# The neighbour's row at a layer's start: from a halo buffer into its place in the image

### What is the reference?

```python
y = jax.nn.relu(x)
y = lax.conv_general_dilated(y, dw_kernel, (1, 1), padding='SAME', feature_group_count=C) + dw_bias
y = lax.conv_general_dilated(y, pw_kernel, (1, 1), padding='SAME') + pw_bias
inv = gamma * lax.rsqrt(moving_var + 0.001)
y = y * inv + (beta - moving_mean * inv)
```

### Which lines change?

The halo buffer goes. GpSimd and the DMA queue wait until the predecessor's last depthwise of a slot is done; then GpSimd zeroes the near row in the image where the band lies at the image's edge, and the DMA copies the neighbour's row into the other partitions. Each slot has a semaphore of its own for the copy. TensorE and VectorE wait for it at the slot's first operation of the layer and read the near row as any other.

```diff
-        halo = sb("halo", [PARTITIONS, GROUPS, W + 2])
...
+        def near_ready(eng, l, g):
+            if l == 0:
+                return
+            eng.wait_ge(near_copied[g], 16 * l)
+            zeroed = [1, 2] if HALO_ROW[l] == "below" else [0, 2]
+            if g in zeroed:
+                eng.wait_ge(near_zeroed, 2 * (l - 1) + zeroed.index(g) + 1)
...
-                sp.wait_ge(out_written, GROUPS * STRIPS * (l - 1) + GROUPS)
-                sp.wait_ge(dw_done, GROUPS * STRIPS * (l - 1) + GROUPS)
                 sp.wait_ge(borders_ready, 1)
-                for over, over_part, under, under_part in BELOW:
+                for over, over_part, under, under_part in BELOW if HALO_ROW[l] == "below" else (BELOW[1], BELOW[0], BELOW[2]):
                     if HALO_ROW[l] == "below":
-                        sp.dma_start(halo[over_part, over, 1:1 + W],
-                                     edge_row(under, slot_out(l - 1, 0), under_part)).then_inc(near_copied, 16)
+                        sp.wait_ge(dw_done, GROUPS * (STRIPS * l - 1) + over + 1)
+                        sp.dma_start(edge_row(over, slot_in(l, BAND), over_part),
+                                     edge_row(under, slot_out(l - 1, 0), under_part)).then_inc(near_copied[over], 16)
...
                 for g in range(GROUPS):
                     pool.wait_ge(dw_done, GROUPS * (STRIPS * l - 1) + g + 1)
+                    for slot, first, end in edges:
+                        if slot == g:
+                            pool.wait_ge(diag_ready, GROUPS * l + g)
+                            nc.gpsimd.memset(img[first:end, g, at:at + W], 0.0).then_inc(near_zeroed, 1)
+                            zeroed += 1
+                            pool.wait_ge(near_zeroed, zeroed)
                     diagonals(l, g)
...
-                if not any(in_halo(l, row + r * SUBS) for r in range(SUB_ROWS)):
-                    return nc.tensor.matmul(to, weights, row_pair(part, l, g, row, dx), start=start, stop=stop)
-                for r in range(SUB_ROWS):
-                    y = row + r * SUBS
-                    src = halo[part, g, dx:dx + W] if in_halo(l, y) else window(part, l, g, y, 1, dx)[:, 0, :]
-                    last = nc.tensor.matmul(to[:, r * W:(r + 1) * W], weights, src, start=(start and r == 0), stop=stop)
-                return last
+                return nc.tensor.matmul(to, weights, row_pair(part, l, g, row, dx), start=start, stop=stop)
...
                 if starts_layer(t):
                     pe.wait_ge(diag_ready, GROUPS * l + g + 1)
-                    if l > 0:
-                        pe.wait_ge(near_copied, 16 * GROUPS * l)
-                    if l > 1:
-                        pe.wait_ge(halo_zeroed, 2 * (l - 1))
+                    near_ready(pe, l, g)
...
                 if k == 0:
                     input_ready(dve, t, g)
+                    if starts_layer(t):
+                        near_ready(dve, l, g)
                     dve.wait_ge(zv_begun, GROUPS * t + g + 1)
...
-                first, rows = 0, ROWS
-                edges = [r for r in range(ROWS) if in_halo(l, row + r)]
-                if edges:
-                    dve.wait_ge(near_copied, 16 * GROUPS * l)
-                    if l > 1:
-                        dve.wait_ge(halo_zeroed, 2 * (l - 1))
-                    add(t, g, (dy, dx), edges[0], 1, halo[:, g:g + 1, dx:dx + W], zv_partial)
-                    partial[0] += 1
-                    first, rows = (1 if edges[0] == 0 else 0), ROWS - 1
-                if last and edges:
-                    dve.wait_ge(zv_partial, partial[0])
-                add(t, g, (dy, dx), first, rows, window(slice(0, PARTITIONS), l, g, row + first, rows, dx),
-                    zv_ready if last else zv_partial)
+                add(t, g, (dy, dx), window(slice(0, PARTITIONS), l, g, row, ROWS, dx), zv_ready if last else zv_partial)
```

More of the change, by code:

```diff
@@ L104, in conv_stack @@
         out_written = sem("out_written")
-        halo_zeroed = sem("halo_zeroed")
-        near_copied = sem("near_copied")
+        near_zeroed = sem("near_zeroed")
+        near_copied = [sem(f"near_copied{g}") for g in range(GROUPS)]
         far_copied = sem("far_copied")
@@ L132, in slot_out, with near_row @@
             return row + (1 if l % 2 == 0 else 2)
-        def in_halo(l, row):
-            return (row == BAND and HALO_ROW[l] == "below") or (row == -1 and HALO_ROW[l] == "above")
+        def near_row(l):
+            return BAND if HALO_ROW[l] == "below" else -1
         def image(part, g, dx):
@@ L229, in _ @@
             for l in range(1, LAYERS):
-                sp.wait_ge(out_written, GROUPS * STRIPS * (l - 1) + GROUPS)
-                sp.wait_ge(dw_done, GROUPS * STRIPS * (l - 1) + GROUPS)
                 sp.wait_ge(borders_ready, 1)
-                for over, over_part, under, under_part in BELOW:
+                for over, over_part, under, under_part in BELOW if HALO_ROW[l] == "below" else (BELOW[1], BELOW[0], BELOW[2]):
                     if HALO_ROW[l] == "below":
-                        sp.dma_start(halo[over_part, over, 1:1 + W],
-                                     edge_row(under, slot_out(l - 1, 0), under_part)).then_inc(near_copied, 16)
-                    else:
-                        sp.dma_start(halo[under_part, under, 1:1 + W],
-                                     edge_row(over, slot_out(l - 1, BAND - 1), over_part)).then_inc(near_copied, 16)
+                        sp.wait_ge(dw_done, GROUPS * (STRIPS * l - 1) + over + 1)
+                        sp.dma_start(edge_row(over, slot_in(l, BAND), over_part),
+                                     edge_row(under, slot_out(l - 1, 0), under_part)).then_inc(near_copied[over], 16)
+                    else:
+                        sp.wait_ge(dw_done, GROUPS * (STRIPS * l - 1) + under + 1)
+                        sp.dma_start(edge_row(under, slot_in(l, -1), under_part),
+                                     edge_row(over, slot_out(l - 1, BAND - 1), over_part)).then_inc(near_copied[under], 16)
                 sp.wait_ge(out_written, GROUPS * STRIPS * l)
@@ L278, in _ @@
                 diagonals(0, g)
-            nc.gpsimd.memset(img[:, :, 0:PITCH + 1], 0.0)
-            nc.gpsimd.memset(halo[:, :, :], 0.0).then_inc(borders_ready, 1)
+            nc.gpsimd.memset(img[:, :, 0:PITCH + 1], 0.0).then_inc(borders_ready, 1)
+            zeroed = 0
             for l in range(1, LAYERS):
-                if l > 1:
[L284 to L293, removed]
+                edges = ([(1, 2 * GROUP, PARTITIONS), (2, 3 * GROUP, PARTITIONS)] if HALO_ROW[l] == "below"
+                         else [(0, 0, 2 * GROUP), (2, 0, GROUP)])
+                at = slot_in(l, near_row(l)) * PITCH + 1
                 for g in range(GROUPS):
                     pool.wait_ge(dw_done, GROUPS * (STRIPS * l - 1) + g + 1)
+                    for slot, first, end in edges:
[4 more added lines that the diff above has]
+                            pool.wait_ge(near_zeroed, zeroed)
                     diagonals(l, g)
@@ L543, in taps_of, with add @@
                 return [(0, 1)] + [(dx, how) for dx, how in outer] + [(2, 1)]
-            def add(t, g, tap, first, rows, src, sem):
-                to = zv[:, (GROUPS * t + g) % ZV_SLOTS, first:first + rows, :]
+            def add(t, g, tap, src, sem):
+                to = zv[:, (GROUPS * t + g) % ZV_SLOTS, :, :]
                 nc.vector.scalar_tensor_tensor(out=to, in0=src, scalar=tap_weight(layer(t), g, tap), in1=to,
```

### What does the profiler show before the change?

How to read it: one execution, slowest core, us unless ns; L and a number is a source line. 1 busy time by engine, 2 the same in 40 slices (tenths; PEclk the granted TensorE clock), 3 DMA queues, 4 the chain that set the end, 5 groups by cost and what they waited for, 6 DMA issues and landing times.

```text
span 697.3 us, 32669 instructions; the slowest of 8 cores (694.2 to 697.3 us)
## 1 busy us (share of the span) xinstructions
PE 649.1 (93%) x15744; PEld 304.5 (44%) x15744; DVE 575.8 (83%) x396; ACT 465.5 (67%) x269; POOL 11.6 (2%) x22
## 2 busy tenths in 40 slices
PE   3869999999997999999999799999999799999995
PEld 1324444445452444444444254444545244454442
DVE  4999999995299999999279999999729999899930
ACT  3776887776755576766585486676675557776744
POOL 1000000001000000000100000000100000000000
PEclk9989999999998999999999999999999899999998
DMA  7832343300000000000000000000000122233336
GB/s 209 297 109 108 110 153 117 123 3 4 3 19 2 18 3 3 4 4 3 3 18 4 2 19 3 3 4 3 3 4 18 56 104 113 113 144 122 121 150 212
DMA packets 8915, 43.73 MB, mean 63 GB/s; under 512 B 1040, under 2 KB 3408, under 8 KB 8400
## 3 DMA queue, kind: packets, MB, share of 16 engines
q1 hardware_dynamic: 8640, 41.54, 17.1%
q10 hardware_dynamic: 144, 0.11, 0.1%
HBM read 20.74 MB, written 19.35 MB: 58 GB/s over the span
## 4 chain that ended last, share of the span: by engine, by line
PE 73%; DVE 17%; issue 4%; ACT 3%; DMA 1%; ACTq 0%; DVEq 0%
PE ps L320 38%; PE ps L404 25%; DVE zv L547 13%; PE ps L329 11%; DVE zv L574 4%; ACT zv L442 1%; DMA img<-x_dram 1%; ACT img L470 1%; ACT z L455 1%; DVE img L534 0%; DMA small<-small_dram 0%; ACTq L67 0%; DVEq L587 0%; ACTq L460 0%; DVEq L556 0%
## 5 line engine op out<-in xcount | busy, mean ns | idle before, releaser
L547 DVE SCALAR_TENSOR_TENSOR zv<-img,small,zv 128x1792 f32<-128x1792 f32 (+1 forms) x176 | 357.3, 2066 | 65.3 <-ACT zv L442 64.5
L320 PE MATMUL ps<-img,diag 32*64 32x448 f32 (+1 forms) x7424 | 356.8, 548 | 17.9 <-DVE img L534 11.8
L455 ACT ACTIVATE z<-ps 128x1792 f32<-128x1792 f32 x84 | 139.8, 1665 | 170.7 <-PE ps L329 146.6
L320 PEld LDWEIGHTS ps<-img,diag 32*64 32x64 f32 (+1 forms) x7424 | 140.3, 124 | 217.3 <-issue 190.8
L404 PE MATMUL ps<-z,pw_bn 32*32 32x448 f32 (+1 forms) x5376 | 233.4, 541 | 0.4 <-issue 0.4
L574 DVE SCALAR_TENSOR_TENSOR zv<-img,small,zv 128x896 f32<-128x896 f32 x192 | 212.9, 1151 | 1.0
L442 ACT ACTIVATE zv<-img,small 128x1792 f32<-128x1792 f32 x84 | 157.4, 1874 | 27.7 <-PE ps L329 15.5
L470 ACT ACTIVATE img<-ps,bias,scale 128x1792 f32<-128x1792 f32 (+1 forms) x85 | 155.2, 1827 | 24.0 <-PE ps L404 24.0
L404 PEld LDWEIGHTS ps<-z,pw_bn 32*32 32x32 f32 (+1 forms) x5376 | 111.7, 117 | 103.9 <-issue 80.5
L329 PE MATMUL ps<-zv,small 32*32 32x448 f32 x2688 | 125.3, 563 | 21.2 <-DVE zv L547 20.9
L329 PEld LDWEIGHTS ps<-zv,small 32*32 32x32 f32 x2688 | 48.6, 104 | 59.3 <-issue 35.9
(11 more groups left out here) (19 smaller groups left out, 4.9 us busy)
## 6 DMA issues: line engine op xcount, KB each, us to landing
out_dram<-img SPq DMA_DIRECT2D x20, 900.0 KB, 4.1
img<-x_dram SPq DMA_DIRECT2D x18, 900.0 KB, 6.0
img<-x_dram SPq DMA_DIRECT2D x3, 1125.0 KB, 11.2
out_dram<-img SPq DMA_DIRECT2D x4, 225.0 KB, 4.8
pw_bn<-pw_dram SPq DMA_DIRECT2D x1, 576.0 KB, 16.0
halo<-img SPq DMA_DIRECT2D x3, 112.0 KB, 2.0
img<-img SPq DMA_DIRECT2D x3, 112.0 KB, 2.0
halo<-img SPq DMA_DIRECT2D x3, 84.0 KB, 3.8
```

Of the source, the lines that this page charges most:

```text
L320: return nc.tensor.matmul(to, weights, row_pair(part, l, g, row, dx), start=start, stop=stop)
L455: nc.scalar.activation(z[:, q % Z_SLOTS, :, :], ps[m % 2][:, :, 0:BLK], ACT.Copy).then_inc(z_ready, 1)
L547: nc.vector.scalar_tensor_tensor(out=to, in0=src, scalar=tap_weight(layer(t), g, tap), in1=to, op0=ALU.mult, op1=ALU.add).then_inc(sem, 1)
```

### How fast was the old version?

| what | value |
|---|---|
| median of 3 runs | 698.62 us |
| the profiled execution | 699.23 us, span 697.3 us |
| TensorE busy (matmul) | 649.1 us, 93% |
| VectorE busy | 575.8 us, 83% |
| ScalarE busy | 465.5 us, 67% |
| GpSimd busy | 11.6 us, 2% |
| chain that ended last | PE 73%, DVE 17%, issue 4%, ACT 3%, DMA 1% |

### What was predicted before the run?

VectorE's taps were taken to set the pace at the start of layers 1 to 3. Removing eleven halo operations at 0.452 + 0.03 - 0.23 = 0.25 us each saves 2.8 us, giving 695.8 us, range 693.3 to 698.0 us.

### Did it help?

Change in run time: -0.19%.

The changed kernel takes 696.72 us (median of 13 runs) against 698.21 us for the kernel before (13 runs). The ratio is 0.9981, 95% interval 0.9972 to 0.999: 1.3 us faster (698.21 x 0.0019), between 0.7 and 2.0 us. One run of each kernel took far longer (753.91 and 773.52 us, the latter with four cores at a mean clock of 0.83) and is left out of the ratio. The profiled execution of the changed kernel took 696.28 us with a span of 694.1 us. It and the one of before (699.23 us) are single executions; the difference of the two spans is not the measurement.

What follows compares the result with a forecast made beforehand.

Steps and rivals of the forecast that it cites:

- VectorE is on the path at the layer starts, and TensorE waits: Start of layers 1 to 3: VectorE's taps run without pause from 187.05 us; TensorE merges only sums VectorE has finished.
- Counting nothing for TensorE's unsplit matmuls: TensorE's outer taps get shorter but it waits for VectorE's sum: counted nothing, at most a microsecond more per layer.
- the later copy and the zeroing end before anybody asks: Slot 2's copy leaves at 178.39 us, lands by 185.2 us; VectorE's first taps start at 187.05 us or later.
- the rival: Later copies and zeroing delay VectorE's first tap some 2.5 us at three layer starts: 703.3 us; no separate chance given.
- each of eleven halo operations is worth 0.25 us, 2.8 us in all: VectorE, layers 1 to 3: dropping each saves 0.452 + 0.03 us, the wider operation costs 0.23 us; three, five, three operations.

### Why was the prediction right in its direction and too large in its size?

**The cause.** The changed kernel is 1.3 us faster (ratio 0.9981, 0.9972 to 0.999) because VectorE, which sets the pace for some 34 us at the start of layers 1 to 3, no longer does the neighbour's row as an operation of its own. With that split alone put back, undisturbed cores (those whose mean granted clock stayed above 0.96, while others on the same chips spent long stretches at 0.81) took 694.7 us, against 694.4 us for the kernel before; with only TensorE's split put back they took 692.2 us and kept the gain; with both back, so that only the place and time of the copy differ, 694.5 us. The stretch from VectorE's first tap of a layer to the merge (TensorE adding VectorE's sum to its own) where TensorE takes over is 34.20, 34.08 and 34.19 us before and 33.43 us in each layer after. This is shown for undisturbed cores.

**The forecast time and the gain.** 695.8 us was forecast, a gain of 2.8 us on 698.62 us, and 696.72 us measured, a gain of 1.3 us. The stated range of 693.3 to 698.0 us took in anything from 5.3 to 0.6 us gained, so that 696.72 us lies in it says little for the size.

**That VectorE is on the path at the layer starts, and TensorE waits.** Right. At the start of layer 1 the unsplit matmuls took 35.71 us of TensorE's time where the split ones took 37.75 us, and it only waited 2.03 us longer; VectorE's stretch was 33.43 us with either. Counting nothing for TensorE's unsplit matmuls was right for undisturbed cores. On the chips with long stretches at 0.81 the kernels with unsplit matmuls had medians of 760.4 to 783.0 us against 733.5 to 736.4 us for the others; the prediction had nothing on this, and the cause is open.

**That the later copy and the zeroing end before anybody asks.** Right. The kernel with both splits back, but with the late copy, took what the kernel before takes. The last copy of layer 1 left at 178.1 us and landed at most 3.6 us later, 5 us ahead of VectorE's first tap at 186.76 us. The zeroing takes 0.28 us, VectorE's first tap came 8.70 us behind the start of the old layer's last pointwise, against 8.67 us before, and the rival, a delay of some 2.5 us at each of three layer starts that would raise the time to 703.3 us, did not show; no row stood behind its 2.5 us, and the runs show 0.03 to 0.05 us.

**That each of eleven halo operations is worth 0.25 us, 2.8 us in all.** This is the step that missed. It took the price of layer 1, where a semaphore wait stands between the one-row and the wide operation, for all eleven. Layers 1 and 3 gave what was said, 0.76 us of VectorE's stretch for three operations each. Layer 2 gave 0.65 us for five and not 1.25 us: there the two pieces are not chained, the wide one starts 0.37 us behind the start of a one-row operation that lasts 0.45 us, and joining them saves only 0.13 us. A kernel with the split and a wait behind every one-row operation showed it: layer 2's stretch grew from 34.08 to 34.70 us, to the 0.25 us each that the prediction had assumed. The source told the two cases apart (the wait is taken only for a slot's last tap) and the prediction passed over it. Less 0.03 to 0.05 us by which VectorE's first tap starts later, the path became 2.06 us shorter.

**What is left between 2.06 and 1.3 us.** In the profiled execution of the changed kernel the last pointwise, on which only TensorE works towards the end, ran at a granted clock of 0.81 for part of its time and took 0.66 us more in the mean of the cores than the 10.00 us of the kernel before. 2.06 - 0.66 = 1.4 us would be the measured gain. The other executions fit: all twelve near 696 us have mean clocks of 0.964 to 0.978 and a mean core span of 692.8 us, against 0.98 and 692.2 us for the same kernel on undisturbed cores in later runs, and between undisturbed cores the gain is 2.2 us (694.4 to 692.2 us, with TensorE's split back). That this explains it is still argued and not shown: a later profile of the same changed kernel has the clock at 1.00 there and 10.00 us, but the clocks of the other executions at that very place are not known, nor those of the kernel before beside them, and the interval reaches to 2.0 us by itself. The prediction had no term for the clock.

### What carries over to other kernels?

An operation cut in two costs its fixed part twice, and how much that is depends on whether the second piece has to wait for the first: price each one from rows of its own kind, and read the waits in the source before multiplying one difference by a count. When two engines both get less to do in the same stretch, only the one that the other waits for gives the time; the wait of the other grows by as much, and putting each part back alone tells them apart. A gain of 0.2% is better read from the chain, where the same stretch repeats within 0.02 us on all cores, than from the total. But look at the total and the granted clock as well: a kernel that is 0.2% faster at the full clock can spend more of its time at 0.81, as the medians of 760.4 against 736.4 us on one chip show.

### What did the runs show of the hardware that was not expected?

**A clock of 0.81.** Besides the full clock of 2.4 GHz and half of it, cores ran at 0.81 while TensorE was busy without a pause: for 7 to 16 us where one layer follows another in the first profile of the changed kernel, on all cores, and on the chips of the later runs for about 160 us at a time on some cores and not on others, most often in the profiles from 58 us or from some 395 to 415 us on, up to three times in an execution. In these later runs the two cores of a pair (0 and 1, 2 and 3, 4 and 5, 6 and 7) always went together, their mean clocks within 0.006. A core of the changed kernel, or of it with TensorE's split, whose mean clock was 0.90 took 728 to 736 us instead of 692 us. The Trainium skill, TensorE: Matmul & The Clock Gate, Part 1, tells of a peak-current limiter at 13/16 of the clock that takes a whole die when a third core on it starts dense matmuls. The traces agree with the figure (0.81). They do not agree that all dense load on eight cores brings it, or that it takes a whole die: the kernel before ran a whole execution at 1.00 between its pauses, and in the profile of the changed kernel with TensorE's split back cores 0 and 1 were at 0.81 from 58 to 220 us while cores 2 and 3 of the same die were not.

**The half clock behind the wait.** In every kernel, on most cores, TensorE waits some microseconds for VectorE at the merge near 216 us, and the granted clock then goes to 0.5 (1.2 GHz) and returns after a few microseconds. The windows of the kernel before, core 2 (window, length, busy us and instructions of PE, PEld, DVE, ACT, POOL, then the granted clock, the DMA share and GB/s):

```profile
217.00:219.00 2.00, 0.00 (x0) 0.00 (x0) 2.00 (x2) 2.00 (x2) 0.00 (x0) 1.00 0.00 0
...
221.00:223.00 2.00, 1.75 (x35) 0.33 (x35) 2.00 (x3) 0.00 (x0) 0.00 (x0) 0.50 0.00 0
...
227.00:229.00 2.00, 2.00 (x49) 0.78 (x43) 2.00 (x3) 0.46 (x1) 0.00 (x0) 0.89 0.00 0
```

It falls only after TensorE has stood still, and stays down when work is there again. The merge of 1.81 us that begins at 221.25 us runs at the half clock throughout. What it takes at the full clock shows on core 0 of the changed kernel with TensorE's split back, where TensorE had waited only some 1.3 us and the granted clock stayed at 1.00 (chain, start us and us):

```profile
238.07 1.05 PE ps L340 x32
239.12 3.23 PE ps L332 x64
```

The merge and the matmuls behind it, which take 1.05 + 3.23 = 4.28 us there, took 5.94, 6.74 and 5.81 us at the starts of layers 1, 2 and 3 in the mean of the eight cores before and 6.12, 6.02 and 6.57 us after. The half clock so costs 1.5 to 2.5 us at a layer's start; where it falls differs between cores and layers, and in these two executions it moved from layer 2 to layer 3 with little change of the sum (18.5 against 18.7 us). That is why no single layer's length shows the gain: layer 2, from one last pointwise to the next, became 1.3 us shorter on its own (166.0 to 164.7 us) with only 0.60 us from VectorE.
